# An attention block with a Fourier feed-forward on one core: squares moved to ScalarE, banks copied out at once, the first batch started by head pairs, projections reordered

## Chip, cores and metric

The kernel runs on one core of a Trainium2 chip. The metric is the device time of one execution in microseconds (us); lower is better. Engines are TensorE (PE in the profile; PEld are its weight loads), VectorE (DVE), ScalarE (ACT), GpSimd (POOL) and SyncE (SP), which here only issues DMAs.

## What is computed

Input is x of shape (8, 512, 128), eight batches of 512 tokens. In fp32:

```
x = x + layernorm(attention(layernorm(x)))
x = x + layernorm(fourier(layernorm(x)))

attention: t = rmsnorm(x) * norm_w;  q = t @ Wq (16 heads of 64);  k, v = t @ Wkv (8 heads of 64)
           q = l2norm(q) * (q_gamma + 1) * 8;  k = l2norm(k) * (k_gamma + 1) * 8
           s = tanh(q.k / 50) * 50 / 8;  causal mask;  softmax
           out = sum over the two query heads of a key head of (p @ v);  out @ Wout
fourier:   real(ifft(fft(x) @ W)) + bias      (one 128 x 128 matrix, worked out once)
```

## The kernel before

A batch has 4 tiles of 128 tokens (T = 4) and 8 *units*: a unit is one query head of each of two key heads, and two units (g = 0, 1) make a *head pair* i = 0 to 3. For a unit, TensorE computes transposed scores in three parts u = 0, 1, 2 (`scores`, L337: key blocks 0, 1, and 2 with 3) into two score buffers; ScalarE takes `tanh` of each part into a probability buffer `prob` (L554, four buffers of 2560 columns) and then one `exp` over all 2560 (L561); GpSimd sets the masked triangles to zero (`mask`, L674, three instructions); VectorE splits the first 1792 columns into two fp16 halves, `p_hi` (L847) and `p_lo` (L849, prob - p_hi) in `halves`; TensorE multiplies by the values (`values`, L362, L364 in fp16 halves, L368 in fp32, once for each of two heads h) into `acc`; and VectorE divides by the row sums (`weigh`: L856 reciprocal, L860 og) and adds the two units (L867 otok).

Around that run, software-pipelined by hand over batches:

- *prep* for a later batch: tokens are transposed (`token_transpose`, L299), each tile is projected in four chunks of 512 columns (`project`, L310) through two PSUM banks, ScalarE copies the chunks out (`p_copy`, L510, L521), GpSimd squares q and k (`squares`, L653, 128x1536), VectorE sums them by head (`sum_squares`, L806), takes the inverse root in 14 small steps (`inverse_norms`, L824 to L833) and scales q and k (`normalize`, L838); then TensorE transposes them by head pair (`transposes`, L321) and ScalarE copies them (`t_copy`, L531, L534). `v_halves` (L660, L662) splits the values on GpSimd.
- *post* for the batch before: `o_transposes` (L378), `out_project` (L389) into bank use "op", from which VectorE takes the statistics and, after GpSimd's root (L636), the first residual (L878); `x1_transpose` (L398), `mixing` (L406) into bank use "mix", from which VectorE takes y (L891); statistics, second residual (L904) and the store.

The order of work is written out by hand: each engine has its own `iteration(b, ...)`, which lists its steps for pair 0 to 3, and `bank_sequence` gives the order in which the two PSUM banks are used. Each engine works in order, and semaphores tie them. Batch 0 and batches 5, 6 and 7 stand as straight code; batches 1 to 4 are a loop of two batches a turn.

Ahead of batch 0 the set-up multiplies all weights by norm_w (`setup_weights`), centres them with a matmul (L475), projects all four tiles of batch 0 and the first of batch 1, and squares, sums, and normalises tile by tile. The Fourier matrix is worked out in `setup_mix`, in pair 0 of batch 0. At the end `values` of the last two units, and the post steps of batch 7 over all four tiles at once, follow one another.

## Time and profile before

| | |
|---|---|
| median of 3 runs | 862.06 us (859.3 to 863.63) |
| profiled execution | 860.92 us, its span 859.2 us |
| mean granted TensorE clock | 0.887 |
| busy, share of the span | PE 81%, PEld 57%, DVE 69%, ACT 55%, POOL 40% |
| instructions | 16242 |

A share is busy time over the whole span. The span runs from the first to the last instruction; times in the rows are counted from its start. Matmuls are pipelined and their modelled ends overlap a little, so starts are the better measure of them. PE's clock is given as a share of its full 2.4 GHz.

### The profile page before, as it was taken

The page shows a single profiled execution, that of the slowest core. Times are in us where ns is not written, and L with a number is a line of the kernel's source. Part 1 is how long each engine was busy: PE and PEld are TensorE (multiplying, and loading weights), DVE is VectorE, ACT ScalarE, POOL GpSimd, SP SyncE. Part 2 cuts the span into 40 slices and gives each one's busy share as a digit, 9 for nine tenths or more (in the row PEclk, how much of TensorE's full clock was granted, in tenths as well). Part 3 has the DMA queues.
Part 4 walks back from the last instruction along what each step waited for, and adds up shares of the span by engine and source line. Part 5 has one row for each costly group of instructions (what it writes and reads, how often), then busy time and mean ns, then how long its engine had stood idle before and what let it go on. Part 6 is the DMA issues. An engine that isn't in the chain of part 4 may idle for free.

```text
span 859.2 us, 16242 instructions
## 1 busy us (share of the span) xinstructions
PE 699.7 (81%) x6556; PEld 488.2 (57%) x6556; DVE 592.7 (69%) x958; ACT 472.9 (55%) x531; POOL 347.2 (40%) x350
## 2 busy tenths in 40 slices
PE   5726898888979888888989888889979886898864
PEld 2213665656656655557656655557646755776663
DVE  3645669597688849597596949797697849645523
ACT  2414677564657466574657556674667455574610
POOL 1442463245444545146443634346442626113301
PEclk9958899898999899898889899998999898898855
DMA  3000000000000000100001000000000000000000
GB/s 113 0 13 1 2 2 25 2 1 2 2 23 16 2 1 2 40 1 1 2 1 38 1 2 1 26 1 2 1 2 25 1 2 1 26 2 1 2 25 13
DMA packets 14437, 9.01 MB, mean 10 GB/s; under 512 B 657, under 2 KB 14106, under 8 KB 14362
## 3 DMA queue, kind: packets, MB, share of 16 engines
q1 hardware_dynamic: 14362, 7.94, 3.3%
q8 instruction: 55, 0.90, 0.4%
q14 instruction: 20, 0.16, 0.1%
HBM read 5.84 MB, written 2.10 MB: 9 GB/s over the span
## 4 chain that ended last, share of the span: by engine, by line
PE 57%; DVE 18%; issue 13%; ACT 6%; POOL 4%; DMA 1%; POOLq 0%; SPq 0%; DVEq 0%; ACTq 0%
PE score L337 14%; PE bank L310 11%; PE acc L368 10%; PE acc L362 7%; PE acc L364 6%; DVE p_lo L849 4%; PE bank L389 4%; PE bank L321 3%; DVE p_hi L847 3%; ACT prob L561 2%; DVE ssq L806 2%; POOL prob L674 2%; PE bank L378 1%; ACT kT L531 1%; POOL sq L653 1%
## 5 line engine op out<-in xcount | busy, mean ns | idle before, releaser
L674 POOL TENSOR_SCALAR_AFFINE_SELECT prob<-prob 128x256 f32<-128x256 f32 (+1 forms) x192 | 126.9, 691 | 316.7 <-ACT prob L561 316.7
L554 ACT ACTIVATE prob<-score 128x768 f32<-128x768 f32 (+1 forms) x192 | 164.2, 880 | 164.6 <-PE score L337 163.7
L337 PE MATMUL score<-qT,kT 64*128 64x512 f32 (+3 forms) x1024 | 192.0, 488 | 4.0 <-issue 3.6
L362 PE MATMUL acc<-vs,p_hi 128*128 128x65 f16 x896 | 143.2, 204 | 58.6 <-issue 44.5
L849 DVE TENSOR_TENSOR p_lo<-prob,p_hi 128x1792 f16<-128x1792 f32 x64 | 165.6, 2588 | 2.2
L362 PEld LDWEIGHTS acc<-vs,p_hi 128*128 128x128 f16 x896 | 102.0, 114 | 99.7 <-issue 79.5
L310 PE MATMUL bank<-w_c,xT 128*128 128x512 f32 x256 | 135.0, 668 | 27.4 <-DVE xres L878 18.3
L561 ACT ACTIVATE prob<-prob,exp_bias 128x2560 f32<-128x2560 f32 x64 | 155.2, 2425 | 0.0
L368 PE MATMUL acc<-vs,prob 128*128 128x65 f32 x768 | 151.8, 312 | 0.0
L364 PE MATMUL acc<-vs,p_hi 128*128 128x64 f16 x896 | 142.5, 204 | 0.0
L364 PE MATMUL acc<-vs,p_lo 128*128 128x64 f16 x896 | 142.1, 203 | 0.0
L362 PE MATMUL acc<-vs,p_lo 128*128 128x65 f16 x896 | 142.0, 203 | 0.0
L847 DVE CAST p_hi<-prob 128x1792 f16<-128x1792 f32 x64 | 74.7, 1167 | 90.8 <-POOL prob L674 90.8
L337 PEld LDWEIGHTS score<-qT,kT 64*128 64x128 f32 x1024 | 93.7, 201 | 57.0 <-issue 43.5
L653 POOL TENSOR_TENSOR sq<-qk 128x1536 f32<-128x1536 f32 x32 | 99.5, 3109 | 58.8 <-DVE ssq L806 41.4
L368 PEld LDWEIGHTS acc<-vs,prob 128*128 128x128 f32 x768 | 122.4, 218 | 0.0
L310 PEld LDWEIGHTS bank<-w_c,xT 128*128 128x128 f32 x256 | 44.5, 203 | 108.9 <-ACT qk L510 33.3
L362 PEld LDWEIGHTS acc<-vs,p_lo 128*128 128x128 f16 x896 | 94.3, 105 | 0.0
L364 PEld LDWEIGHTS acc<-vs,p_hi 128*128 128x128 f16 x896 | 93.0, 104 | 0.1
L364 PEld LDWEIGHTS acc<-vs,p_lo 128*128 128x128 f16 x896 | 92.9, 104 | 0.0
L510 ACT COPY qk<-bank 128x512 f32<-128x512 f32 x96 | 56.3, 586 | 66.4 <-PE bank L310 66.1
L321 PE MATMUL bank<-ident,qk 128*128 128x128 f32 x384 | 58.2, 291 | 27.4 <-DVE qk L838 15.7
(109 smaller groups left out, 803.0 us busy)
## 6 DMA issues: line engine op xcount, KB each, us to landing
xin<-in_L_attn_tokens_dram SPq DMA_DIRECT2D x8, 256.0 KB, 3.2
xres<-in_L_attn_tokens_dram SPq DMA_DIRECT2D x8, 256.0 KB, 3.2
out_dram<-res SPq DMA_DIRECT2D x8, 256.0 KB, 2.4
prob<-in_L_attn_Wkv_dram SPq DMA_DIRECT2D x1, 512.0 KB, 4.7
prob<-in_L_attn_Wq_dram SPq DMA_DIRECT2D x1, 512.0 KB, 5.5
w_out<-in_L_attn_Wout_dram SPq DMA_DIRECT2D x1, 256.0 KB
late<-dft_dram SPq DMA_DIRECT2D x1, 192.0 KB
late<-n_L_ffn_w_freq_real_dram SPq DMA_DIRECT2D x1, 64.0 KB
```

Source lines behind the costliest of these rows:

```text
L310: pe.matmul(bank_of(*use)[:], xT[:, t * P:(t + 1) * P], w_c[:, c * 512:(c + 1) * 512], start=True, stop=True).then_inc(written(*use)[0], 1)
L321: mm = pe.transpose(bank_of(*use)[:, t * P:(t + 1) * P], qk[par][:, t, (3 * i + k) * P:(3 * i + k + 1) * P], ident[:])
L337: mm = pe.matmul(s[:, h, at:at + N - j * P], kT[i % 2][rows, j * P:(j + 1) * P], qT[i % 2][rows, g, j * P:N], start=True, stop=True)
L362: pe.matmul(o, pr[k % 2][:, at:at + P], vs16[par][:, j, head, 0:DH + 1], start=(j == 0 and part == 0), stop=False)
L364: mm = pe.matmul(o[:, 0:DH], pr[k % 2][:, at:at + P], vs16[par][:, j, head, DH + 2:], start=False, stop=(j == t and part == 1))
L368: mm = pe.matmul(o, prob[k % 4][:, at:at + P], vs32[par][:, j - HALF_J, head, :], start=False, stop=(j == t))
L554: act.activation(prob[k % 4][:, at:at + 2 * w].rearrange("p (g n) -> p g n", g=2), score[(UNITS * k + u) % 2][:, :, 0:w], ACT.Tanh).then_i ...
L561: act.activation(prob[k % 4][:], prob[k % 4][:], ACT.Exp, bias=exp_bias[:, 0:1], scale=SOFTCLAMP * DH ** -0.5).then_inc(exp_done, 1)
L653: gp.tensor_tensor(sq[:], qk[par][:, t, :], qk[par][:, t, :], ALU.mult).then_inc(sq_done, 1)
L674: gp.affine_select(out=blk, in_=blk, compare_op=ALU.is_ge, fill=0.0, base=0, pattern=[[0, 2], [0, 2], [1, P]] if n == 1 else [[0, 2], [1, P]],
L847: ve.tensor_copy(p_hi[k % 2][:], prob[k % 4][:, 0:P_HALF]).then_inc(hi_done, 1)
L849: ve.tensor_tensor(p_lo[k % 2][:], prob[k % 4][:, 0:P_HALF], p_hi[k % 2][:], ALU.subtract)\
```

## The change

- `squares` moves from GpSimd to ScalarE (`ACT.Square`); GpSimd centres the tokens in place of it (`center_tokens`), so that the weights need no centring matmul any more; the weights go straight into `w_c`.
- The banks "op" and "mix" are copied to SBUF by ScalarE as soon as they are written (`attn_copy`, `y_copy`); VectorE reads the copies. The copy of the mixing lies in `res`, the store's buffer. The second residual of a batch and its store move one batch later (`late`).
- The loop goes; all eight batches are straight code, and every wait has a constant.
- `exp` is two instructions, columns 0 to 1791 and 1792 to 2559; `mask` is four instructions of 128x256, two behind each part. There are three probability buffers instead of four, and a third buffer for the values of tile 2.
- `values` runs both heads in one piece; scores, projections, transposes and o-transposes stand in another order; tiles 0 and 1 of a batch are projected two batches ahead, tiles 2 and 3 one ahead. The sums and the inverse root move in VectorE's order with them; the root takes 13 steps.
- Batch 0 starts by head pairs: loads of weights are split, `first_project` projects q and k of one pair for all tiles, and only pair 0 is squared, summed and normalised ahead of the first scores; the others and the v projections follow among the steps of batch 0, as do all four tiles of batch 1. The set-up of the Fourier matrix and of `w_out` is spread over batch 0.
- TensorE runs transposes of the identity with no use for their result at the start (`warm`) and around the last two units (`last_warm`). At the end the post steps of batch 7 run in halves of two tiles, and VectorE shares the copies.

```diff
     if b == -1:
-        return ([("xT", 0)] + [("pj", t, c) for t in range(T) for c in range(4)] + [("xT", 1)]
-                + [("pj+", 0, c) for c in range(4)] + [("tr", 0, k) for k in range(3)])
+        return [("xT0",)] + [("tr", 0, k) for k in range(3)]
...
-        prob = [sb(f"prob{i}", [P, P_LEN]) for i in range(4)]
+        prob = [sb(f"prob{i}", [P, P_LEN]) for i in range(3)]
...
-            def squares(m, t, par):
-                for c in (1, 2):
-                    wait(gp, *copied(*tile_use(m, t, c)))
-                wait(gp, ssq_done, T * m + t)
-                gp.tensor_tensor(sq[:], qk[par][:, t, :], qk[par][:, t, :], ALU.mult).then_inc(sq_done, 1)
+            def squares(m, t, par):
+                for c in (1, 2):
+                    wait(act, *copied(*tile_use(m, t, c)))
+                wait(act, ssq_done, T * m + t)
+                act.activation(sq[:], qk[par][:, t, :], ACT.Square).then_inc(sq_done, 1)
...
+            def attn_copy(b):
+                wait(act, *written(b, "op"))
+                act.copy(attn.rearrange("p t d -> p (t d)"), bank_of(b, "op")[:]).then_inc(copied(b, "op")[0], 1)
+
+            def y_copy(b, p):
+                wait(act, *written(b, "mix"))
+                wait(act, res_free, 16 * (p + 1))
+                act.copy(y[:].rearrange("p t d -> p (t d)"), bank_of(b, "mix")[:]).then_inc(copied(b, "mix")[0], 1)
...
-                act.activation(prob[k % 4][:], prob[k % 4][:], ACT.Exp, bias=exp_bias[:, 0:1],
-                               scale=SOFTCLAMP * DH ** -0.5).then_inc(exp_done, 1)
+                for part in (slice(0, P_HALF), slice(P_HALF, P_LEN)):
+                    act.activation(prob[q % 3][:, part], prob[q % 3][:, part], ACT.Exp, bias=exp_bias[:, 0:1],
+                                   scale=SOFTCLAMP * DH ** -0.5).then_inc(exp_done, 1)
...
+            def center_tokens(m, par):
+                for t in range(T):
+                    gp.tensor_scalar(xin[par][:, t, :], xin[par][:, t, :], ln[0][1][:, t, 0:1], None, ALU.subtract)\
+                      .then_inc(x_centered, 1)
...
+            def first_project(i):
+                for t in range(T):
+                    wait(pe, first_copied, 2 * i + t // 2 - 1)
+                    mm = pe.matmul(score[t // 2][:, t % 2, 0:PAIR_W], xT[:, t * P:(t + 1) * P],
+                                   w_c[:, i * PAIR_W:(i + 1) * PAIR_W], start=True, stop=True)
+                    if t % 2 == 1:
+                        mm.then_inc(first_written, 1)
...
+            def iteration(b, par, post, late, prep, ahead):
                 p, nb = b - 1, b + 1
                 for i in range(PAIRS):
                     scores(b, i, 0, 0)
                     scores(b, i, 0, 1)
+                    if i == 2:
+                        transposes(b, 3, par)
+                    if i >= 1:
+                        values(b, par, G * i - 2)
...
+                    scores(b, i, 0, 2)
+                    scores(b, i, 1, 0)
...
+                    if post and prep and i == 0:
                         project(nb, 2)
                     if post and i == 1:
+                        o_transposes(b, p, (0, 1))
+                    if post and ahead and i == 2:
+                        project(b + 2, 0, (0, 1))
+                    if post and ahead and i == 3:
+                        project(b + 2, 1)
...
+                    scores(b, i, 1, 1)
+                    scores(b, i, 1, 2)
+                    if post and i == 1:
+                        o_transposes(b, p, (2, 3))
+                    if i >= 1:
+                        values(b, par, G * i - 1)
```

In each pair, VectorE's order stays: weigh of the even unit before, halves of the odd unit before, other steps, halves of this pair's even unit, weigh of the odd unit before, other steps.

## Rows read from the trace of the kernel before

**Rows 1.** Windows: stretch, us, busy PE PEld DVE ACT POOL, clock, DMA share, GB/s.

```profile
0.00:61.45 61.45, 29.92 (x73) 12.54 (x73) 29.86 (x67) 16.91 (x27) 20.29 (x31) 0.85 0.15 44
61.45:148.06 86.61, 72.70 (x637) 48.42 (x637) 57.13 (x85) 53.88 (x60) 36.25 (x34) 0.89 0.02 7
...
541.50:637.39 95.89, 82.83 (x817) 57.08 (x817) 75.40 (x117) 58.60 (x66) 45.10 (x43) 0.95 0.02 7
637.39:735.48 98.09, 80.59 (x805) 57.94 (x805) 76.49 (x113) 55.64 (x61) 41.07 (x38) 0.90 0.02 7
735.48:831.10 95.62, 80.12 (x905) 65.47 (x904) 47.10 (x80) 49.84 (x48) 19.78 (x33) 0.81 0.05 12
831.10:859.20 28.10, 12.85 (x61) 11.29 (x60) 8.75 (x39) 2.93 (x5) 3.60 (x6) 0.56 0.03 10
```

**Rows 2.** Timeline of TensorE in batch 2: start, length, line, operation.

```profile
254.05 0.92 PE L337 MATMUL score<-qT,kT 64*128 64x256 f32 x8
...
267.61 0.65 PE L321 MATMUL bank<-ident,qk 128*128 128x128 f32 x4 [0.24 <-ACT kT L531]
268.19 3.79 PE L310 MATMUL bank<-w_c,xT 128*128 128x512 f32 x8
271.91 1.77 PE L337 MATMUL score<-qT,kT 64*128 64x512 f32 x8
...
275.31 0.92 PE L337 MATMUL score<-qT,kT 64*128 64x256 f32 x8
...
294.51 3.84 PE L389 MATMUL bank<-w_out,late 128*128 128x128 f32 x32
```

**Rows 3.** Same timeline, rows with idle time before them (in brackets, with its releaser).

```profile
252.36 0.20 PE L362 MATMUL acc<-vs,p_hi 128*128 128x65 f16 x1 [2.78 <-DVE og L860]
285.44 0.19 PE L362 MATMUL acc<-vs,p_hi 128*128 128x65 f16 x1 [2.87 <-issue]
309.41 4.54 PE L310 MATMUL bank<-w_c,xT 128*128 128x512 f32 x6 [3.03 <-DVE xres L878]
```

**Rows 4.** p_lo (count, min/median/max ns); batch 2 timelines of POOL and DVE.

```profile
L849 DVE TENSOR_TENSOR p_lo<-prob,p_hi x64: 2024/2026/4451, 75.8 to 823.0; 128x1792 f16<-128x1792 f32 x64
...
246.00 3.57 POOL L653 TENSOR_TENSOR sq<-qk 128x1536 f32<-128x1536 f32 x1
...
247.01 4.45 DVE L849 TENSOR_TENSOR p_lo<-prob,p_hi 128x1792 f16<-128x1792 f32 x1
...
274.84 3.09 DVE L824 TENSOR_SCALAR ssg<-ssq,floor 128x24 f32<-128x24 f32 x2
```

**Rows 5.** Groups by line and form: count, busy us, mean ns, idle before.

```profile
L849 DVE TENSOR_TENSOR p_lo<-prob,p_hi 128x1792 f16<-128x1792 f32 x64 | 165.6, 2588 | 2.2
L561 ACT ACTIVATE prob<-prob,exp_bias 128x2560 f32<-128x2560 f32 x64 | 155.2, 2425 | 0.0
L554 ACT ACTIVATE prob<-score 128x768 f32<-128x768 f32 x128 | 101.9, 808 | 70.3 <-PE score L337 69.4
L847 DVE CAST p_hi<-prob 128x1792 f16<-128x1792 f32 x64 | 74.7, 1167 | 90.8 <-POOL prob L674 90.8
L674 POOL TENSOR_SCALAR_AFFINE_SELECT prob<-prob 128x256 f32<-128x256 f32 x128 | 71.8, 561 | 316.7 <-ACT prob L561 316.7
L860 DVE TENSOR_TENSOR og<-acc,rden 128x512 f32<-128x512 f32 x64 | 44.2, 691 | 3.1
L806 DVE TENSOR_REDUCE ssq<-sq 128x24 f32<-128x1536 f32 x32 | 55.8, 1744 | 20.5 <-POOL sq L653 20.5
L831 DVE TENSOR_TENSOR ysq<-rn 128x48 f32<-128x48 f32 x48 | 10.0, 208 | 1.8
```

**Rows 6.** Set-up: timeline of ScalarE and VectorE, and the wait of TensorE.

```profile
0.80 1.28 ACT L502 ACT_TABLE_LOAD   x1 [0.80 <-PEq L986]
...
7.91 0.48 DVE L722 TENSOR_SCALAR prob<-prob,nw_col 128x512 f32<-128x512 f32 x1 [2.91 <-DMA prob<-in_L_attn_Wq_dram]
...
PE acc L420 <- DVE late L761: 7.8, 1, 7.8
```

More of the change, by code:

```diff
@@ L41 @@
 HALF_J = 2
-RN_STEPS = 14
+LAST_WARM = 12
+RN_STEPS = 13
+PAIR_HEADS = HEADS // PAIRS
+PAIR_W = PAIR_HEADS * DH
+WARM = 20
 def bank_sequence(b):
@@ L273, in store @@
                 sp.dma_start(out_t[p], res[:]).then_inc(res_free, 16)
-            def iteration(b, par, post, prep, ahead, more):
-                if more:
+            def iteration(b, par, post, late, prep, ahead):
+                if b <= B - 4:
                     load_tokens(b + 3, 1 - par)
+                if late:
+                    store(b - 2)
                 if post:
                     load_residual(b - 1)
-                    store(b - 1)
             load_tokens(2, 0)
-            loop(sp, iteration)
+            batches(iteration)
+            store(B - 2)
             load_residual(B - 1)
-            store(B - 1)
-            sp.wait_ge(res_free, 16 * (B + 1))
+            for half in range(2):
+                tiles = slice(2 * half, 2 * half + 2)
+                wait(sp, res_done, T * (B - 1) + 2 * (half + 1))
+                sp.dma_start(out_t[B - 1][:, tiles], res[:, tiles]).then_inc(res_free, 16)
+            sp.wait_ge(res_free, 16 * (B + 2))
         @block.tensor
@@ L374, in o_transposes @@
+                mm.then_inc(av_done, 1)
+            def o_transposes(b, p, tiles):
                 wait(pe, o_done, PAIRS * (p + 1))
-                for t in range(T):
+                for t in tiles:
                     wait(pe, *vacant(b, "ot", t))
@@ L428, in iteration @@
+            def iteration(b, par, post, late, prep, ahead):
                 p, nb = b - 1, b + 1
@@ L594, in iteration @@
                     if prep and i == 3:
                         t_copy(nb, 0)
+                    if b == 0 and i == 3:
+                        squares(2, 0, 0)
+                        p_copy(2, 1, 0)
             token_copy(0)
-            for c in range(2):
-                act.wait_ge(w_centered, c + 1)
-                act.copy(w_c[:, c * 512:(c + 1) * 512], score[0][:, c, :]).then_inc(w_ready, 1)
-            for t in range(T):
-                p_copy(0, t, 0)
-            token_copy(1)
@@ L613, in _ @@
+            batches(iteration)
+            for t in (0, 2):
+                wait(act, last_ot, t + 1)
+                act.copy(oT[:, t].rearrange("p c n -> p (c n)"), score[t // 2][:, 0, :]).then_inc(last_oT[0], 1)
+            for half in range(2):
+                cols = slice(2 * half * P, 2 * (half + 1) * P)
+                wait(act, *written(B, "x1T", half))
+                act.copy(x1T[:, cols], bank_of(B, "x1T", half)[:, 0:2 * P]).then_inc(copied(B, "x1T", half)[0], 1)
         @block.gpsimd
@@ L702, in iteration @@
-                    if ahead and i == 3:
-                        squares(b + 2, 0, par)
+                        rstd(1, p, EPS_LN)
             rstd_tokens(0, 0)
-            for t in range(T):
-                squares(0, t, 0)
             rstd_tokens(1, 1)
+            center_tokens(1, 1)
             v_halves(0, 0)
-            squares(1, 0, 1)
-            loop(gp, iteration)
+            batches(iteration)
             mask(B - 1, UN - 1)
-            rstd(1, B - 1, EPS_LN)
-            rstd(2, B - 1, EPS_LN)
@@ new lines, in _ @@
+            batches(iteration)
+            halves(B - 1, UN - 1)
+            weigh(B - 1, UN - 2, True)
+            mix_out(B - 1, B - 2)
+            y_stats(B - 2)
+            weigh(B - 1, UN - 1, True)
+            second_residual(B - 2)
+            for t in (1, 3):
+                wait(ve, last_ot, t + 1)
+                ve.tensor_copy(oT[:, t].rearrange("p c n -> p (c n)"), score[t // 2][:, 1, :]).then_inc(last_oT[1], 1)
+            for half in range(2):
+                wait(ve, last_op, half + 1)
+                stats_half(1, half, lambda t: acc[:, half, (t % 2) * P:(t % 2 + 1) * P])
```

798 lines of the change are left out of this document (514 added, 284 removed).

## Prediction

> **What bounds the kernel now.** The engine shares of the whole span are an average over stages, so I began with the busy time by stretch, cut where each batch's first scores start [rows 1]. There is a set-up of 61.45 us in which TensorE works for half the time, a first batch of 86.6 us, six batches (1 to 6) that take (735.48 - 148.06) / 6 = 97.9 us each, a last one of 95.6 us at a granted clock of 0.81, and a tail of 28.1 us at 0.56. In a middle batch (5) no engine is full: TensorE 82.8 of 95.9 us, VectorE 75.4, ScalarE 58.6, GpSimd 45.1.
>
> Then TensorE's timeline of batch 2, to price its work without waits [rows 2]. From 254.05 to 275.31 it does everything that a head pair needs, and two projected tiles besides, with no gap over 0.24 us: 21.26 us. A tile is 271.91 - 268.19 = 3.72 us. So a pair costs 21.26 - 2 x 3.72 = 13.8 us. A batch is 4 pairs (55.3), 4 tiles (14.9), the output projection (3.8), six sets of four transposes at 0.65 for o, x1 and x (3.9) and the mixing, priced as two such sets (1.3): 79.2 us. Batches 1 to 5 take (637.39 - 148.06) / 5 = 97.9 us, so 18.7 us of each is waiting or slow clock.
>
> The rows with idle time in front name most of it [rows 3]. They are the 2.78, 2.87 and 3.03 us in batch 2 (values held for og, values held for p_lo, a projection held until the residual has left its bank), 8.7 us together. The rest are shorter waits of the same kinds and slow clock: middle batches stand at 0.95 of full clock or less.
>
> Why VectorE is late is in its own rows [rows 4]. p_lo takes 2.03 us in the median and 4.45 at most; the long one in batch 2 stands against a POOL square of 3.57 us that began a microsecond before. (64 p_lo are 165.6 us, where 64 x 2.03 is 129.7: 36 us too much in the kernel, fifteen long ones.) Two tiny maxima beside another square take 3.09 us, and they are what the 2.87 us stall hangs on: they stand ahead of p_lo in VectorE's queue.
>
> **The change, part by part.**
> *Squares to ScalarE.* This removes four GpSimd squares of up to 3.57 us a batch and what VectorE loses beside them: 36 / 8 = 4.5 us of p_lo, and the maxima's 2.6, some 7 us: 75 to 68. ScalarE gets four squares of 1536 columns: by the exp row 2.425 x 1536 / 2560 = 1.46, by two tanh rows of 768 1.62 [rows 5]. I take 1.5, so 6 us.
> *Exponential in two parts.* The exp and tanh rows give a slope of (2425 - 808) / 1792 = 0.90 ns a column and a fixed part of 0.12 us; the cost is between nothing and 0.2 us each, 0.12 taken: 1 us of ScalarE a batch. Masks become four of 128x256 (0.56 us each alone). p_hi can start when 1792 columns are done, about 0.7 us earlier. But the last two masks now run beside p_hi and p_lo.
> *Banks copied out at once.* Two copies of 0.6 us on ScalarE; the 3.03 us go, and what the mixing's bank costs in the same way, because the bank no longer waits for GpSimd's root and VectorE's residual. y sits in the store's buffer, so y's copy waits for the store, issued half a batch earlier: hidden.
> ScalarE's sum is 58.6 + 6 + 1 + 1.2 = 66.8 us, more than 80% of the new batch. It is the nearest to full, and it works in order.
> *Order.* Values of both heads run in one piece. Between the values of a pair's two units TensorE then has the scores of three parts (about 3.5 us) and one other piece. VectorE needs for it og 0.7, p_hi 1.2 and p_lo 2.0 [rows 4, 5], with og's small reciprocal and handovers some 4.3. In every pair of a middle batch the other piece (1.2 to 3.7 us) covers that; in batches 6 and 7 it is missing in some pairs, and 1 to 3 us a pair stay.
> *Unrolled.* Batch 5, which stands behind the loop as straight code, takes 95.9 us where the mean of batches 1 to 5 is 97.9 [rows 1]. So straight code costs nothing that shows, and may give 2 us a batch; I take nothing of its own for it, as it is within the stalls below.
> For batches 1 to 5 I let two thirds of the 18.7 us go: 85 us each, **-64 us**. (All gone would be 79, a third gone 92.) Batch 6 has two tiles and a transpose less, 79.2 - 8.1 = 71, with 7 of stalls 78 against 98.1: **-20**.
>
> *Set-up.* The centring of weights goes, and only the first head pair is projected, squared and normalised ahead of the first scores. The full weights are there at 7.9 [rows 6], the first pieces no later. Then: two scalings 1.0, four projections of 384 columns 0.75 x 3.72 = 2.8, copies 1.6, square 1.5, sum 1.75 [rows 5], 13 steps of the root at 0.24 from start to start (each 0.21 busy) 3.1, normalising 1.75, transposes and copies 2.6. Sum 24.0 us for the first scores, where they are at 61.45.
> The first batch takes over what was put off: three tiles more than before (11.2 us), and 14 us of VectorE (three sums, three normalisings at 1.75 and a longer root of 3.3) (57 to 71, thus nearly full). The 7.8 us in which TensorE waited for the Fourier product's copy [rows 6] go, as other work stands in between, and 6 us of other stalls: 86.6 + 11.2 - 7.8 - 6 = 84. Batch 1 starts at 108 where it was 148.06: **-40**.
>
> *End.* The last batch has 79.2 less 14.9 for tiles, 0.65 for tokens and 1.95 for the next batch's transposes, 61.7, and two last values of 3.4 (1.7 a head, from 271.91 + 1.7 to 275.31 [rows 2]): 68.5, so 27 of its 95.6 us are waits and half clock. With exp queued earlier, halves ahead of weighing and the filler transposes to keep the clock, I leave 8: 76. The tail in halves, at more clock, 24 instead of 28.1. **-24**.
>
> Sum: 859.2 - 40 - 64 - 20 - 24 = 711 us of span. The profiled execution took 860.92, 1.7 more, and the median of the runs is 1.1 above that: **714 us**.
>
> **A rule weighed.** The trace has p_lo at either 2.03 or 4.45 us, not in between, the longer one beside a GpSimd square [rows 4], and that looks like waiting for the other's end, not sharing. The Trainium skill (SBUF — State Buffer, Who interferes with whom) says that a VectorE instruction with two SBUF inputs and a GpSimd one that reads SBUF exclude each other for a whole instruction. The trace agrees with it. It also speaks against this change, since the centring of tokens and a fourth mask go to GpSimd, beside p_lo; by it the price is that of the rival below, where by the sum above it is nothing.
>
> **Rivals.**
> *ScalarE paces the batch.* It has 66.8 us of work and a fixed order, and squares stand ahead of tanh's that free the score banks. For: TensorE already waits 0.24 us for it in each pair's transposes [rows 2]. Against: its copies and tanh's have slack of a few us. If only a third of the stalls goes, batches 1 to 5 take 92, and the others lose 5 each: 714 + 35 + 15 = 764.
> *Masks and p_lo lock each other.* Two masks of 0.56 us fall into p_hi and p_lo of each of 64 units, 1.1 us. Half of it on the path is 36 us: 750.
> *Square is not in the loaded table.* There is one load of 1.28 us in the trace [rows 6]; tanh and exp share it. 32 squares with a switch to and back would be 64 x 1.28 = 82 us of ScalarE: 796. The Trainium skill (ScalarE: Activation LUTs, Table sets: the hidden batching unit) says that cheap functions are in every set; no row shows it for this one.
> *Slower: three probability buffers hold the units back.* Four become three. A buffer is held from the first tanh to the end of the values one pair later, 21.3 + 5.1 = 26.4 us [rows 2], 8.8 us a unit; a unit now takes 12.2. It makes the kernel slower only once a buffer is held for more than 3 x 12.2 = 36.7 us; at 39 it is 13 a unit and 862 + 50 = 912. Nothing in the rows comes near.
>
> **How the numbers follow.** The forecast has 0.71, its own range 690 to 740 (batches of 81 to 90). ScalarE pacing 0.17, locks 0.06, tables 0.03, buffers 0.02, and 0.01 that all comes out even. The range goes from 685 (batches at 81 and a set-up 6 us shorter) to 770 (ScalarE pacing); it leaves out tables, buffers, no change, and a little at each end. Within 0.5%, 4 us, is what runs of this kernel can't tell from no change. Faster 0.97, same 0.01, slower 0.02.
>
> **What the profile after would show.** First scores near 24 us, batch 1 near 108, batches 83 to 88 us apart; p_lo near 2.0 in all but a few rows and squares of 1.5 us on ScalarE; no gap ahead of projections that names a residual; one table load; ScalarE busy near 67 us a batch. Wrong would be: tanh rows late behind squares with TensorE idle for them (ScalarE), p_lo at 2.6 or more (locks), values waiting for masks, or a first batch beyond 95 us because VectorE is full there.

## Result, and the profile after

The changed kernel takes **673.52 us** (median of 4 runs, 672.9 to 674.06), where the kernel before took 860.68 us in the same session: a ratio of 0.782, 95% interval 0.780 to 0.785. The prediction was 714 us, range 685 to 770. The sign was right; the time is 40 us below the forecast and 11 us below the range.

First the page of the kernel after, its span, the engine shares and the chain that ended last, by engine and by line:

```profile
span 671.2 us, 15822 instructions
PE 622.4 (93%) x6616; PEld 446.9 (67%) x6616; DVE 524.6 (78%) x945; ACT 522.8 (78%) x636; POOL 319.8 (48%) x419
...
PE 55%; ACT 30%; DVE 9%; issue 4%; POOL 1%; POOLq 0%; ACTq 0%; DVEq 0%
PE bank L317 15%; PE score L370 13%; ACT prob L728 11%; ACT prob L720 9%; PE acc L402 7%; PE bank L352 5%; PE acc L395 4%; ACT sq L704 4%; PE acc L397 4%; PE bank L422 4%; DVE p_lo L1112 2%; ACT kT L673 2%; ACT late L682 1%; DVE p_hi L1110 1%; POOL prob L914 1%
```

TensorE now works for 93% of the span; VectorE is at 9% of the chain, and ScalarE at 30%. The windows, cut again where a batch's first scores start, answer to [rows 1] (same columns):

```profile
0.00:22.22 22.22, 19.28 (x83) 13.37 (x83) 14.08 (x50) 13.29 (x15) 3.62 (x22) 1.00 0.37 110
22.22:118.98 96.76, 82.25 (x666) 52.31 (x668) 71.59 (x104) 70.78 (x89) 36.80 (x52) 0.91 0.03 9
...
274.39:352.11 77.72, 75.12 (x816) 53.46 (x817) 64.03 (x115) 65.23 (x81) 42.37 (x50) 1.00 0.04 11
...
507.84:581.13 73.29, 67.86 (x797) 50.36 (x797) 60.22 (x104) 57.86 (x70) 32.84 (x42) 1.00 0.03 9
581.13:653.50 72.37, 68.62 (x934) 56.14 (x934) 50.01 (x92) 51.91 (x59) 31.33 (x44) 1.00 0.04 9
653.50:671.20 17.70, 8.82 (x60) 7.70 (x60) 11.16 (x44) 1.92 (x4) 5.34 (x12) 0.75 0.16 45
```

Batches 1 to 5 take (507.84 - 118.98) / 5 = 77.8 us each. (The cut at 118.98 lies 0.5 us behind the first scores of batch 1, which start at 118.51; no reading hangs on it.) In a middle one TensorE is idle for 77.72 - 75.12 = 2.6 us, at full clock; in batch 5 of the kernel before it was idle for 13.1 us, and its 82.8 us of work ran at 0.95 [rows 1]. In batch 0 nothing of the kind happened: 96.76 - 82.25 = 14.5 us idle, where it was 86.61 - 72.70 = 13.9.

What is left of waiting in a middle batch can be listed in full. These are the rows of TensorE's timeline of batch 3 (274.39 to 352.11) that have idle time in front, with what ended it:

```profile
274.39 1.77 PE L370 MATMUL score<-qT,kT 64*128 64x512 f32 x8 [0.33 <-issue]
291.44 0.66 PE L352 MATMUL bank<-ident,qk 128*128 128x128 f32 x4 [0.54 <-ACT kT L673]
293.73 1.98 PE L317 MATMUL bank<-w_c,xT 128*128 128x512 f32 x4 [0.20 <-ACT qk L649]
309.50 1.15 PE L352 MATMUL bank<-ident,qk 128*128 128x128 f32 x8 [0.24 <-ACT late L682]
310.83 0.66 PE L352 MATMUL bank<-ident,qk 128*128 128x128 f32 x4 [0.19 <-ACT kT L673]
319.18 0.66 PE L352 MATMUL bank<-ident,qk 128*128 128x128 f32 x4 [0.69 <-ACT kT L673]
350.63 1.14 PE L352 MATMUL bank<-ident,qk 128*128 128x128 f32 x8 [0.38 <-ACT res L692]
```

None is over 0.7 us, none stands ahead of values, and none names VectorE: the three stalls of [rows 3] have no answer here. All but the first name a copy of ScalarE. Together they are 2.57 us.

The groups by line and form answer to [rows 4, 5]: the four squares' new place, the exponential in two parts, the two bank copies (L687 copies the bank "op", L692 the bank "mix"), and p_lo.

```profile
L1112 DVE TENSOR_TENSOR p_lo<-prob,p_hi 128x1792 f16<-128x1792 f32 x64 | 132.4, 2069 | 2.2
L728 ACT ACTIVATE prob<-prob,exp_bias 128x1792 f32<-128x1792 f32 x64 | 114.6, 1790 | 0.0
L728 ACT ACTIVATE prob<-prob,exp_bias 128x768 f32<-128x768 f32 x64 | 59.6, 932 | 0.0
L1053 DVE TENSOR_REDUCE ssq<-sq 128x24 f32<-128x1536 f32 x28 | 48.7, 1741 | 20.3 <-ACT sq L704 20.3
L704 ACT ACTIVATE sq<-qk 128x1536 f32<-128x1536 f32 x28 | 41.4, 1479 | 0.0
L687 ACT COPY late<-bank 128x512 f32<-128x512 f32 x7 | 4.1, 586 | 22.0 <-PE bank L422 22.0
L692 ACT COPY res<-bank 128x512 f32<-128x512 f32 x7 | 4.1, 590 | 1.2 <-PE bank L437 1.2
L622 ACT ACT_TABLE_LOAD x1 | 1.3, 1283 | 0.8 <-PEq L1315 0.8
```

There is one table load, so Square, tanh and exp share a table here. p_lo has lost its long rows. Its form, and that of the four masks, each with shortest, median and longest in ns:

```profile
L1112 DVE TENSOR_TENSOR p_lo<-prob,p_hi x64: 2024/2105/2108, 39.8 to 646.5; 128x1792 f16<-128x1792 f32 x64
...
L914 POOL TENSOR_SCALAR_AFFINE_SELECT prob<-prob x128: 403/409/1918, 31.4 to 644.3; 128x256 f32<-128x256 f32 x128
L919 POOL TENSOR_SCALAR_AFFINE_SELECT prob<-prob x128: 402/409/2188, 32.2 to 645.5; 128x256 f32<-128x256 f32 x128
```

A mask takes 0.41 us alone and up to 2.19 us, and p_lo at most 2.11. The long masks are those that start while VectorE is inside one of three large instructions: 35 masks behind a p_hi (1.29 us in the mean), 14 behind a p_lo (2.15) and 15 behind the scaling of q and k (`normalize`, 1.69). Two masks in a row, first behind p_hi and then behind p_lo:

```profile
502.62 1.09 DVE L1110 CAST p_hi<-prob 128x1792 f16<-128x1792 f32 x1 [2.23 <-POOL prob L914]
502.64 3.49 POOL L919 TENSOR_SCALAR_AFFINE_SELECT prob<-prob 128x256 f32<-128x256 f32 x2
503.75 2.11 DVE L1112 TENSOR_TENSOR p_lo<-prob,p_hi 128x1792 f16<-128x1792 f32 x1
```

So the lock of [rows 4] is still there, but GpSimd now stands on the losing side. The Trainium skill (SBUF — State Buffer, Who interferes with whom) says that the order of issue decides who blocks; here p_lo starts ahead of the mask, and the trace agrees.

### The profile page after: what moved, and what is told of

Its sections match the earlier page's. It is cut to its first block, busy times and chain, and to the rows that moved or that the text cites. A ratio compares the mean times of both kernels' runs of the same rounds, so it can differ in the third digit from the quotient of the medians.

```text
span 671.2 us, 15822 instructions
## 1 busy us (share of the span) xinstructions
PE 622.4 (93%) x6616; PEld 446.9 (67%) x6616; DVE 524.6 (78%) x945; ACT 522.8 (78%) x636; POOL 319.8 (48%) x419
## 4 chain that ended last, share of the span: by engine, by line
PE 55%; ACT 30%; DVE 9%; issue 4%; POOL 1%; POOLq 0%; ACTq 0%; DVEq 0%
PE bank L317 15%; PE score L370 13%; ACT prob L728 11%; ACT prob L720 9%; PE acc L402 7%; PE bank L352 5%; PE acc L395 4%; ACT sq L704 4%; PE acc L397 4%; PE bank L422 4%; DVE p_lo L1112 2%; ACT kT L673 2%; ACT late L682 1%; DVE p_hi L1110 1%; POOL prob L914 1%
## 5 line engine op out<-in xcount | busy, mean ns | idle before, releaser
L914 POOL TENSOR_SCALAR_AFFINE_SELECT prob<-prob 128x256 f32<-128x256 f32 x128 | 61.6, 505 | 297.8 <-ACT prob L728 297.8
L370 PE MATMUL score<-qT,kT 64*128 64x512 f32 (+3 forms) x1024 | 165.9, 451 | 3.0 <-issue 2.0
L728 ACT ACTIVATE prob<-prob,exp_bias 128x1792 f32<-128x1792 f32 (+1 forms) x128 | 167.3, 1361 | 0.0
L395 PE MATMUL acc<-vs,p_hi 128*128 128x65 f16 x896 | 129.0, 193 | 8.3 <-issue 4.4
L402 PE MATMUL acc<-vs,prob 128*128 128x65 f32 x768 | 134.9, 285 | 0.0
L1112 DVE TENSOR_TENSOR p_lo<-prob,p_hi 128x1792 f16<-128x1792 f32 x64 | 132.4, 2069 | 2.2
L395 PE MATMUL acc<-vs,p_lo 128*128 128x65 f16 x896 | 128.2, 193 | 0.0
L919 POOL TENSOR_SCALAR_AFFINE_SELECT prob<-prob 128x256 f32<-128x256 f32 x128 | 112.0, 898 | 2.6
L317 PE MATMUL bank<-w_c,xT 128*128 128x512 f32 x224 | 110.7, 623 | 2.5 <-ACT qk L649 1.8
L402 PEld LDWEIGHTS acc<-vs,prob 128*128 128x128 f32 x768 | 106.7, 193 | 0.0
L395 PEld LDWEIGHTS acc<-vs,p_lo 128*128 128x128 f16 x896 | 88.5, 99 | 0.0
L397 PEld LDWEIGHTS acc<-vs,p_lo 128*128 128x128 f16 x896 | 86.9, 97 | 0.0
L352 PE MATMUL bank<-ident,qk 128*128 128x128 f32 x384 | 59.4, 291 | 18.4 <-ACT kT L673 11.4
L352 PEld LDWEIGHTS bank<-ident,qk 128*128 128x128 f32 x384 | 43.4, 147 | 40.2 <-ACT kT L673 21.0
```

The costliest lines, as they stand in the source:

```text
L317: pe.matmul(bank_of(*use)[:], xT[:, t * P:(t + 1) * P], w_c[:, c * 512:(c + 1) * 512], start=True, stop=True).then_inc(written(*use)[0], 1)
L352: mm = pe.transpose(bank_of(*use)[:, t * P:(t + 1) * P], qk[par][:, t, (3 * i + k) * P:(3 * i + k + 1) * P], ident[:])
L370: mm = pe.matmul(s[:, h, at:at + N - j * P], kT[i % 2][rows, j * P:(j + 1) * P], qT[i % 2][rows, g, j * P:N], start=True, stop=True)
L395: pe.matmul(o, pr[k % 2][:, at:at + P], vs16[par][:, j, head, 0:DH + 1], start=(j == 0 and part == 0), stop=False)
L397: mm = pe.matmul(o[:, 0:DH], pr[k % 2][:, at:at + P], vs16[par][:, j, head, DH + 2:], start=False, stop=(j == t and part == 1))
L402: mm = pe.matmul(o, prob[q % 3][:, at:at + P], vs[:, head, :], start=False, stop=(j == t))
```

## Experiments

All ratios are to the kernel before, run beside each one, with 95% intervals. The kernel after was not run again beside them, and the kernel before has medians of 857.97 to 860.68 us in the five sessions, so a difference of 2 or 3 us to the kernel after is not told apart by times alone. The length of a batch is read from the profile as the time from one batch's first `rden` (the reciprocal in `weigh`) to the next's; five of them, from batch 1's first `rden` to batch 6's, are the middle batches. In the kernel before they are 96 to 100 us, in the kernel after 77.7 (one of 78.0).

### Parts of the change in the order of before

**b_copies**: the banks are copied by ScalarE, VectorE reads the copies, and all else stays.

```diff
+            def attn_copy(b):
+                wait(act, *written(b, "op"))
+                act.copy(attn.rearrange("p t d -> p (t d)"), bank_of(b, "op")[:]).then_inc(copied(b, "op")[0], 1)
...
+                    if post and i == 1:
+                        attn_copy(b)
+                    if post and i == 3:
+                        y_copy(b)
...
-                wait(ve, *written(b, "op"))
-                stats(1, p, lambda t: bank_of(b, "op")[:, t * P:(t + 1) * P])
+                wait(ve, *copied(b, "op"))
+                stats(1, p, lambda t: attn[:, t, :])
```

> The kernel before with one part: the banks of the output projection and of the mixing are copied out by ScalarE at once, VectorE reads the copies. If the bank is what holds TensorE, the idle times of 3.03 and 1.62 us go and 5 to 6 us of a middle batch with them, with the slow clock behind them: 97.9 to about 92.5, 822 us in all. Rival: VectorE is late for another step behind it anyway, and half comes back: 840 us or more.

Measured 824.46 us, 0.960 (0.953 to 0.967), 33.8 us below the kernel before in its session; batches of 88.5 to 94.6. What goes is what was expected: TensorE's waits of projections for the residual and for y (18.3 and 7.9 us in the kernel before) are gone, and those ahead of the values (58.6 us) stay at 59.4.

**b_squares**: only the squares move to ScalarE.

```diff
-                gp.tensor_tensor(sq[:], qk[par][:, t, :], qk[par][:, t, :], ALU.mult).then_inc(sq_done, 1)
+                act.activation(sq[:], qk[par][:, t, :], ACT.Square).then_inc(sq_done, 1)
```

> The kernel before with one part: all squares on ScalarE, in the same places of the order. If the wait of VectorE for a GpSimd square is the main cause of the 18.7 us of waits and slow clock, p_lo is 2.03 us everywhere and batches go from 97.9 to about 90 (800 us). Rival: the order leaves VectorE late whatever p_lo costs, and only the idle time behind og goes: 95, 838 us. ScalarE has room for it here, so slower is not expected.

Measured 786.37 us, 0.916 (0.910 to 0.922), 71.8 us below the kernel before in its session and better than either theory; batches of 85.5 to 90.8, about 10 us shorter, and the first `rden` 5.8 us earlier, as the squares of the set-up moved too. The groups of VectorE in this kernel show what the squares had cost it:

```profile
L848 DVE TENSOR_TENSOR p_lo<-prob,p_hi 128x1792 f16<-128x1792 f32 x64 | 131.8, 2059 | 2.2
...
L823 DVE TENSOR_SCALAR ssg<-ssq,floor 128x24 f32<-128x24 f32 x32 | 7.6, 237 | 1.5
L866 DVE TENSOR_TENSOR otok<-og 128x512 f32<-128x512 f32 x32 | 24.0, 750 | 1.5
```

Before, p_lo took 165.6 us [rows 5]; the small maxima and otok, the sum of the two units, took (the kernel before again):

```profile
L824 DVE TENSOR_SCALAR ssg<-ssq,floor 128x24 f32<-128x24 f32 x32 | 27.4, 856 | 1.5
L867 DVE TENSOR_TENSOR otok<-og 128x512 f32<-128x512 f32 x32 | 40.0, 1248 | 1.5
```

33.8 + 19.8 + 16.0 = 69.6 us, and with smaller steps VectorE is 76.5 us less busy (592.7 to 516.2), 9.6 a batch. In a middle batch it is more, from 75.4 us [rows 1] to 63.5. One batch of b_squares (same columns as the windows above):

```profile
400.00:485.80 85.80, 79.43 (x821) 54.36 (x821) 63.51 (x117) 63.53 (x71) 28.82 (x39) 0.98 0.04 10
```

TensorE's idle time falls from 13.1 to 6.4, and its busy time from 82.8 to 79.4 with the same work, at 0.98 of full clock instead of 0.95. So of these 10.1 us 6.7 are stalls and 3.4 are clock: a stall that goes gives back its own length, and then some in clock.

**b_both**: the two edits together.

> The kernel before with both parts, bank copies and squares on ScalarE. If they are separate causes, the two gains add within 1 us a batch. If the order of the steps is what keeps the rest, a middle batch stays above 85 us, and the rest up to the changed kernel's 77.7 belongs to the order.

Measured 754.66 us, 0.879 (0.873 to 0.886); batches of 80.6 to 80.8 (87.0 where the loop turns). The gains add: 33.8 + 71.8 = 105.6 us from the two alone, 103.6 together, all against the same runs of the kernel before (858.21 us). A middle batch was expected above 85 if the order kept the rest; at 80.7 it is already clean. Its window:

```profile
415.31:495.96 80.65, 77.62 (x818) 53.63 (x820) 63.09 (x116) 64.48 (x73) 29.16 (x39) 1.00 0.03 8
```

3.0 us idle at full clock, in the order of before. So the two edits alone take out nearly all the stalls, and what TensorE needs for a batch in the old order is 77.6 us, not the 79.2 of the prediction.

**b_straight**: batches 1 to 4 without the loop.

```diff
-            with eng.Fori(1, B - 4, 2) as b:
+            for b in range(1, B - 4, 2):
```

> The kernel before with its loop written out, nothing else. Batches 1 and 3 begin after a jump, one of them 3.65 us late. Straight code gives 4 to 8 us in all, 853 to 857 us. Rival: fetching straight code costs as much, no change.

Measured 850.8 us, 0.990 (0.987 to 0.993), 7.4 us below the kernel before; batches of 95.6 to 95.7, where the kernel before has 96.6, 100.0, 97.5, 96.0 and 95.9: the time by which the batches of the loop were longer. This is small, and just below the expected 853 to 857.

### Parts undone in the new order

**a_gpsimd_squares**: the squares of batches 1 to 7 back on GpSimd, in its own queue behind the masks, at the same pairs of the order; the first ones of the set-up stay on ScalarE.

```diff
-                act.activation(sq[:], qk[par][:, t, :], ACT.Square).then_inc(sq_done, 1)
+                gp.tensor_tensor(sq[:], qk[par][:, t, :], qk[par][:, t, :], ALU.mult).then_inc(sq_done, 1)
```

> The changed kernel with the squares of batches 1 to 7 back on GpSimd, behind the masks. Theory that the new order covers VectorE's chain: p_lo is long again beside squares, but the pieces between the values still cover it, batches go from 77.7 to 78 to 80, 675 to 690 us. Theory that the shared port was the main cause: VectorE is late again, 84 us or more a batch, 715 us or more.

Measured 686.3 us, 0.801 (0.797 to 0.805): 12.8 us slower than the kernel after, batches of 78.1 to 78.8. The same edit gave 72 us in the old order. By the profiles most of the 12.8 is not in the middle: the first `rden` comes 2.3 us later and the next batch's another 7.4 later (98.1 us instead of 90.7), while the five middle batches are 0.1 to 1.1 us longer, 3.4 together. VectorE is 36 us busier (561.1 to 524.6), but hardly in p_lo. Its groups:

```profile
L1112 DVE TENSOR_TENSOR p_lo<-prob,p_hi 128x1792 f16<-128x1792 f32 x64 | 138.0, 2157 | 2.2
L1130 DVE TENSOR_TENSOR otok<-og 128x512 f32<-128x512 f32 x32 | 42.9, 1341 | 1.1
```

p_lo loses 5.6 us to the squares here (138.0 to 132.4), where it lost 33.8 in the old order. 15.9 us fall on otok (42.9 to 27.0) and 13.5 on p_hi. By its rows only 2 of the 64 p_lo take over 4 us, none of them in a middle batch; in the kernel before it is 14. Of the 28 squares 12 now start 0.2 us behind a p_lo, and then it is the square that is held (4.51 us) and not p_lo (2.11). So the expectation that p_lo would be long again did not come true, although the time of its theory, 675 to 690 us, did.

**a_split_values**: the values of a unit in two pieces, with scores between them, as before.

```diff
-                        values(b, par, G * i - 2)
+                        for h in range(2):
+                            values(b, par, G * i - 2, (h,))
+                            scores(b, i, h, (2, 0)[h])
...
-                    scores(b, i, 1, 1)
-                    scores(b, i, 1, 2)
...
-                        values(b, par, G * i - 1)
+                    for h in range(2):
+                        scores(b, i, 1, 1 + h)
+                        values(b, par, G * i - 1, (h,))
```

> The changed kernel with the old order around the values: head 0, scores, head 1, scores, in both places of a pair; the rest of the new order stays. Between the values of the two units only 1.1 us of scores and the other piece are left, where VectorE needs 4.3. If the cover is what makes the new order fast, pairs 1 and 2 wait 1 to 2 us each and the clock falls: 84 us or more a batch, 715 us and more. Rival: it costs only the seams, some 2 us a batch, 690 us.

The run also moves the second pair of o-transposes ahead of these scores, and ScalarE's copy of them ahead of two tanh's, which the excerpt does not show.

Measured 702.07 us, 0.819 (0.814 to 0.823), 28.5 us slower, between the two expectations; batches of 80.7, where 82 (the seams alone) or 84 and more (the cover) were expected. One of them:

```profile
309.07:389.74 80.67, 77.37 (x818) 53.71 (x818) 63.66 (x114) 65.16 (x81) 38.97 (x50) 1.00 0.04 11
```

TensorE's busy time is back at 77.4, that of b_both. So of the 3.0 us that the one piece gives in a middle batch, 77.37 - 75.12 = 2.25 are TensorE's own work at an unchanged clock, and 0.7 are waits (ends of matmuls are modelled, so the split is less sure than the 3.0). The work is the same, and the values take 193 ns each in both; counted from the traces, TensorE changes 27 times between values and scores in this window, and 10 times in that of the kernel after, so about 0.13 us a change is an estimate from the two windows. The five middle batches are 15 of the some 29 us by which the profiled execution is longer. Of the rest, 7.7 fall between batch 6 and the last (74.2 us instead of 66.5), 4.4 behind that, and 3.0 on the first.

**a_split_gpsimd**: both undone, to learn why the squares were worth 72 us in one order and 12.8 in the other.

> The changed kernel with two parts undone together: squares back on GpSimd and the values of a unit in two pieces with scores between them, as before. Apart they cost 12.8 us (squares) and 28.5 us (pieces), where the squares were worth 72 to 75 us in the order before. If the pieces were what made VectorE's late p_lo costly, the two together cost far more than their sum of 41: near 740 us, batches of 87 or more. If the squares' small price in the new order comes from elsewhere (their place in GpSimd's queue, sums and roots moved), the costs add: near 715 us, batches of 81 to 82.

Measured 739.95 us, 0.860 (0.856 to 0.865); batches of 83.2 to 86.9. That is 66.4 us above the kernel after, where the two apart cost 41.3. With the values in two pieces the squares are worth 37.9 us (740.0 to 702.1), with one piece 12.8. So the pieces account for 25 of the 59 us between 72 and 12.8. The other 34 us lie between the old order and the new one with two pieces; they were not taken apart. TensorE's idle time ahead of the values (sum over the kernel, from the groups of p_hi with 65 columns) goes the same way, and so does the number of p_lo over 4 us, counted from the traces:

| squares on | values | order | time | idle ahead of values | p_lo over 4 us |
|---|---|---|---|---|---|
| GpSimd | two pieces | before | 860.7 | 58.6 | 14 |
| ScalarE | two pieces | before | 786.4 | 23.4 | 0 |
| GpSimd | two pieces | after | 740.0 | 40.9 | 5 |
| GpSimd | one piece | after | 686.3 | 24.1 | 2 |
| ScalarE | two pieces | after | 702.1 | 16.7 | 0 |
| ScalarE | one piece | after | 673.5 | 8.3 | 0 |

The group of the third row of this table, as an example (count, busy, mean ns, idle before):

```profile
L396 PE MATMUL acc<-vs,p_hi 128*128 128x65 f16 x896 | 135.1, 198 | 40.9 <-issue 39.9 <-DVE og L1128 0.9
```

How one such stall comes about is in the timelines of a_split_gpsimd, of GpSimd, VectorE and TensorE around two squares:

```profile
381.44 2.10 DVE L1117 TENSOR_TENSOR p_lo<-prob,p_hi 128x1792 f16<-128x1792 f32 x1
381.64 4.51 POOL L895 TENSOR_TENSOR sq<-qk 128x1536 f32<-128x1536 f32 x1
...
413.99 3.58 POOL L895 TENSOR_TENSOR sq<-qk 128x1536 f32<-128x1536 f32 x1
415.00 4.45 DVE L1117 TENSOR_TENSOR p_lo<-prob,p_hi 128x1792 f16<-128x1792 f32 x1
...
419.55 0.19 PE L396 MATMUL acc<-vs,p_hi 128*128 128x65 f16 x1 [2.00 <-issue]
```

At 381.44 p_lo is first: it takes its 2.10 us and the square 4.51. At 413.99 the square is first: p_lo takes 4.45, and 0.1 us after its end the values start, 2.00 us late. So a p_lo that meets a running square is 2.4 us late. Two things then set the price of the squares. One is how often that happens: 14, 5 and 2 times in the three kernels with squares on GpSimd, as the order decides where a square starts against p_lo. The other is whether TensorE feels it. By the code, between the end of one unit's values and the start of the next's TensorE has two parts of scores when they run in two pieces, and four parts in every other interval when they run in one. That this is cover is read from the order. The run changes both things at once, so how much of the 25 us is cover and how much is fewer meetings is not shown.

**a_one_exp**: one exponential over 2560 columns.

```diff
-                for part in (slice(0, P_HALF), slice(P_HALF, P_LEN)):
-                    act.activation(prob[q % 3][:, part], prob[q % 3][:, part], ACT.Exp, bias=exp_bias[:, 0:1],
-                                   scale=SOFTCLAMP * DH ** -0.5).then_inc(exp_done, 1)
+                act.activation(prob[q % 3][:], prob[q % 3][:], ACT.Exp, bias=exp_bias[:, 0:1],
+                               scale=SOFTCLAMP * DH ** -0.5).then_inc(exp_done, 1)
```

> The changed kernel with exp in one instruction of 2560 columns and all four masks behind it. With TensorE the bound and 12 us of room on ScalarE, no difference: within 0.5% of 673.5, except 1 to 2 us in batches 6 and 7, where the chain is not covered. Rival: p_hi 0.7 us later per unit is on the path, 64 x 0.7, 718 us.

Measured 673.62 us, 0.785 (0.781 to 0.789): no difference from the kernel after. Middle batches are 0.6 us shorter (77.1), but from batch 6 to batch 7 it is 71.4 us instead of 66.5.

**a_no_filler**: without the transposes that TensorE does only to keep busy.

```diff
-LAST_WARM = 12
+LAST_WARM = 0
...
-WARM = 20
+WARM = 0
```

> The changed kernel without the filler transposes at the start and at the end. The set-up's projections then run at half clock at first, 3 to 5 us, and the tail is 2 to 4 us longer: 679 to 683 us. Rival: nothing, as the clock is up within the first projections: within 1 us.

Measured 675.15 us, 0.787 (0.783 to 0.791), so 1.6 us slower, which is less than was expected and more than the rival. In its profile the first scores start at 23.9 instead of 22.2, and from the last batch's first scores to the end it is 91.0 us instead of 90.1; the batches between are the same. The filler is not what keeps the clock at the end: without it the last batch still stands at 1.00, and what follows at 0.74 instead of 0.75. Where the filler stood TensorE now waits 1.60 us, twice, for og.

**a_scalar_plus1** and **a_scalar_plus2**: one or two more squares of 1536 columns ahead of each square, into a buffer that nobody reads: 4 x 1.48 = 5.9 and 11.8 us more for ScalarE in each batch. The square that VectorE waits for comes that much later, too.

```diff
+                for n in range(1):
+                    wait(act, sqx_done, 1 * (T * (m - 1) + t) + n)
+                    act.activation(sqx[:], qk[par][:, t, :], ACT.Square).then_inc(sqx_done, 1)
                 act.activation(sq[:], qk[par][:, t, :], ACT.Square).then_inc(sq_done, 1)
```

> The changed kernel with every square of batches 1 to 7 computed twice on ScalarE (the first result goes to a buffer of its own): 5.9 us more of ScalarE a batch, 71 of 77.7. If TensorE is the bound with slack in ScalarE's order, 0 to 1 us a batch, at most 680 us. If ScalarE was about to pace the batch, most of the 5.9 us shows: 3 us a batch or more, 695 us.

> The same with every square three times: 11.8 us more, ScalarE 77 of 77.7. Now ScalarE must pace: batches of 82 to 86 us, 705 to 730 us. Rival: still under 80 us a batch.

Measured 719.88 us, 0.836 (0.833 to 0.840), batches of 84.5 to 86.1; and 772.86 us, 0.898 (0.894 to 0.901), batches of 90.5 to 93.9. The first falls to the theory that ScalarE was about to pace the batch (695 us or more), and the second is slower than its 705 to 730: 28 squares of 1.48 us are 41.4 us of added work, and the first kernel is 46.4 us slower. TensorE's timeline and one window of the first:

```profile
367.37 1.98 PE L317 MATMUL bank<-w_c,xT 128*128 128x512 f32 x4 [1.19 <-ACT qk L649]
377.80 1.14 PE L352 MATMUL bank<-ident,qk 128*128 128x128 f32 x8 [1.75 <-ACT res L692]
399.32 0.66 PE L352 MATMUL bank<-ident,qk 128*128 128x128 f32 x4 [1.90 <-ACT kT L673]
413.76 1.84 PE L370 MATMUL score<-qT,kT 64*128 64x384 f32 x12 [1.16 <-ACT prob L723]
...
377.80:463.90 86.10, 78.60 (x817) 54.90 (x817) 63.81 (x115) 70.79 (x85) 41.40 (x50) 0.96 0.03 8
```

The first three rows are of the kinds listed for the kernel after, now 1.2 to 1.9 us; the fourth, scores held for a tanh, is new, and it is the sign that the prediction named for ScalarE. Against the middle batch of the kernel after, the idle time rises by 7.50 - 2.60 = 4.9 us and the busy time by 78.60 - 75.12 = 3.5, with the clock at 0.96: 5.9 us of added work cost 8.4 in this batch. It is one of the dearer ones: the batches alternate between 86.1 us and 84.5, the latter with the same idle time at 0.98, and in the mean of the five the cost is 7.7 us, 4.9 idle and 2.8 clock. ScalarE, 84% busy in a middle batch (65.23 of 77.72), has next to no slack in its order.

**a_early_squares**: in batch 0, each square of batch 1 moves up to right behind the copies it needs, and the copy of the Fourier product up behind pair 0's inverse root.

```diff
                         p_copy(*((1, 1, 1), (1, 3, 1), (2, 0, 0))[i - 1])
+                        if i < 3:
+                            squares(1, 2 * i - 1, 1)
...
                             p_copy(1, 2 * i, 1)
+                            squares(1, 2 * i, 1)
...
             inverse_norms(0, 1, 0)
+            setup_product()
```

> The changed kernel with batch 0 reordered: ScalarE squares tiles 0, 1 and 2 of batch 1 right behind their copies instead of behind the next exp, and VectorE copies the Fourier product ahead of two normalising passes. VectorE waits 8.4, 3.1 and 3.7 us for squares in batch 0, and TensorE 5.1 us for the product and 3.5 us for the last normalised tile. If those waits are the path, batch 1 starts at 112 to 114 instead of 118.5, 667 us. Rival: VectorE's work alone (71.6 us of 96.8) sets it, no gain.

Measured 670.51 us (668.63 to 672.72), 0.780 (0.777 to 0.784): some 3 us better, which the times alone do not tell apart from none. What it answers to are these rows of VectorE and TensorE in batch 0 of the kernel after:

```profile
52.90 1.75 DVE L1053 TENSOR_REDUCE ssq<-sq 128x24 f32<-128x1536 f32 x1 [8.36 <-ACT sq L704]
61.69 1.75 DVE L1053 TENSOR_REDUCE ssq<-sq 128x24 f32<-128x1536 f32 x1 [3.14 <-ACT sq L704]
...
37.00 0.79 PE L454 MATMUL acc<-late 128*128 128x128 f32 x2 [5.08 <-DVE late L1007]
110.59 2.90 PE L352 MATMUL bank<-ident,qk 128*128 128x128 f32 x12 [3.48 <-DVE qk L1101]
```

The 8.36 fell to 1.16 and the 5.08 to 1.37, and the first `rden` came 6 us earlier. But the 3.14 stayed (3.02), the transposes for batch 1 still waited 3.52 us for normalised q and k, and batch 1's first scores start at 116.5 instead of 118.5: two thirds of the gain was given back by then, and 112 to 114 was expected. So these waits are only a small part of what makes batch 0 long.

**a_early_mixed_exp**: a_early_squares with one exponential in batches 0 to 5 and two parts in batches 6 and 7.

> The best guess: batch 0 with squares moved ahead (670.5 us) and the exponential in one instruction in batches 0 to 5, where one part was 0.6 us a batch shorter, in two in batches 6 and 7, where two were shorter. Near 667 us if the two gains add; 670 if the slot of an exponential in two only moves a wait.

Measured 666.14 us (665.41 to 670.18), 0.777 (0.774 to 0.780); batches of 77.1 to 77.4, and 66.5 from batch 6 to 7. It is the fastest of the kernels here, 7 us below the kernel after; the two intervals just touch, and the profile shows both gains kept.

## Why the prediction missed

Term by term, from the windows (in us of span, 711 predicted and 671.2 measured):

| term | predicted | measured | off by |
|---|---|---|---|
| first scores | 24.0 | 22.2 | -1.8 |
| first batch | 84 | 96.8 | +12.8 |
| batches 1 to 5 | 5 x 85 = 425 | 388.9 | -36.1 |
| batch 6 | 78 | 73.3 | -4.7 |
| last batch | 76 | 72.4 | -3.6 |
| tail | 24 | 17.7 | -6.3 |

The terms do not all miss the same way: the first batch came out 12.8 us too long and the others together 52.5 us too short. Without the error on the first batch the forecast would have been further off.

**What bounds the kernel: right in kind.** TensorE was delayed by VectorE, and VectorE by GpSimd's squares; b_squares takes away just that and gains 8%. The other cause that it named, banks held until the residual has left them, is shown by b_copies.

**The step that failed is "I let two thirds of the 18.7 us go: 85 us each".** Nearly all of the waits and slow clock went, and so did some of the work. The 7.3 us by which 85 exceeds 77.7 have three sources. The floor of 79.2 was priced too high by 1.6: TensorE's work in the old order at full clock is 77.6 (b_both). The new order itself does the same work in 75.1, 2.3 to 2.5 less (a_split_values gives 2.25 of it back); the prediction took the values in one piece for cover alone. And 2.6 us of waits stayed, where 85 - 79.2 = 5.8 were left. The prediction had walked the order and had found cover for VectorE's 4.3 us in every pair of a middle batch, and then kept a third of the stalls with no row that named them. The slow clock that it counted in the 18.7 us went with the stalls, from 0.95 to 1.00.

**Squares, copies, exponential: ScalarE's prices right, VectorE's relief too small.** Squares were put at 1.5 us and took 1.48, a batch of ScalarE at 66.8 us and took 65.2. The copies were both 0.59 us where 0.6 was taken. VectorE's relief was put at 7 us, 75 to 68; in a middle batch it was 12, down to 63.5 (b_squares), as the sum held p_lo and the maxima and left out otok, which took up to 3.29 us beside a square and 0.69 alone. The long p_lo were 14 and not fifteen. Two parts of an exponential cost 1.79 + 0.93 - 2.43 = 0.30 us more than one and not 0.12, and brought nothing in the middle.

**What each part is worth: not in the prediction.** It priced the stalls of the middle batches in one lump. In the old order the squares were worth 72 us, in the new one with two pieces 38, and in the changed kernel 12.8, where squares on GpSimd seldom meet p_lo. None of these is "the" gain of that edit.

**Set-up and first batch: the times of the start right, the stalls wrong.** First scores at 22.2 against 24.0 is near. But "the 7.8 us go, and 6 us of other stalls" did not happen. These two are all of the 13.9 us that TensorE was idle in batch 0, so the 84 us left it no wait at all (72.7 + 11.2 = 83.9 of work), and it is idle 14.5 us, with 82.3 of work. The wait for the Fourier product is 5.08 instead of 7.8. VectorE has 71.6 us of work there (71 were said) and waits for squares that stand behind exponentials in ScalarE's queue; but a_early_squares takes the longest of these waits away and gains 2 us at batch 1, so most of the 12.8 us stays open. Batch 1 started at 118.5, not 108. A first batch beyond 95 us was to be the sign that VectorE is full there; the length came true, but VectorE is busy for 71.6 of 96.8 us.

**Batch 6 and the end.** Batch 6 had 71 us of work and 7 of stalls in the prediction, and took 67.9 and 5.4. The last batch's work looks well priced, 68.5 against 68.6, but that is luck: the 68.6 hold the filler transposes, and without them (a_no_filler) it is 65.5. So the work was priced 3 to 4 us too high in these batches as in the middle ones. The tail was 24 with no term of its own behind it, and took 17.7 at a clock of 0.75, where it had taken 28.1 at 0.56 [rows 1]; a_no_filler shows that this is not due to the filler, on which the prediction counted to keep the clock.

**Rivals.** *ScalarE paces* did not happen, but was nearest: every row with a wait in a middle batch but one names ScalarE, and 5.9 us more of its work a batch made the time 720. *Masks and p_lo lock each other* is there, with the masks as the losers: they take 173.6 us in all, where 256 at 0.41 would be 105, and TensorE has no wait that names it in a middle batch. (The 0.56 us "alone" of the prediction is a mean that already holds such rows; alone a mask takes 0.41.) *Square's table* did not happen, as there is one load. *Three buffers* left no trace: no tanh waits for the values in the profile; no run went back to four buffers. With a lower bound at batches of 81, the range did not hold a case that the prediction itself had worked out: "all gone would be 79".

Open are, beside the first batch and the 34 us between the orders, the bank copies in the new order: they were not undone there, so what they are worth in it is not known; the 34 us of b_copies are those of both copies in the old one.

## What to carry to other kernels

When stalls of one cause are priced, and the order leaves cover for the late engine everywhere, let all of them go in the likeliest case, and keep the part that stays only where a row names it. Price the work of the bottleneck engine at full clock in the new order, not only its waits: it may be shorter where its kinds of work alternate less. Two edits that attack the same stalls are not worth their sum: from a_split_gpsimd, the squares alone gave 38 us, the one piece alone 54, both 66. Two that attack different stalls (here squares and bank copies, 72 and 34 us) can add. And where two engines exclude each other, look at which of the two starts first in each meeting: here the same squares on GpSimd met p_lo at its start 14 times in one order and 2 times in the other.

## What the runs showed of the hardware

- GpSimd's square and VectorE's p_lo exclude each other in either direction: square first, 3.58 and 4.45 us; p_lo first, 2.10 and 4.51. Short VectorE steps suffer too: the maxima over 24 columns take 0.24 us without squares on GpSimd and 0.86 in the mean with them (up to 2.73), and otok 0.69 us and up to 3.29 (kernel before). GpSimd's masks, 0.41 us alone, take up to 2.19 us behind a p_lo and 1.92 behind the scaling of q and k (kernel after).
- TensorE's granted clock went with its idle time. Middle batches with 2.6 to 3.3 us of idle time stand at 1.00 (the kernel after, b_both, a_split_values), b_squares with 6.4 at 0.98, a_scalar_plus1 with 7.5 at 0.96 or 0.98, and the kernel before with 13.1 at 0.95. In a_scalar_plus1 the slower clock made 2.8 of the 7.7 us that a batch grew by, and none of the idle gaps of its middle batches is over 1.9 us.
- TensorE's own work depended on how its kinds alternate: the same matmuls of a middle batch were 75.1 us of busy time with 10 changes between values and scores, and 77.4 with 27 (kernel after and a_split_values, both at 1.00).
- An in-order engine at 84% busy had no usable slack: one added instruction of 1.48 us in each of four places, 5.9 us, cost a middle batch 7.7 us (a_scalar_plus1).
